# Two conditional layers on one core: the second hidden product of group 3 per sequence, its last product moved, and four small loads moved ahead of a large one

**Profiler page.** The page is one execution under the profiler, slowest core; times in us unless marked ns, Lnnn a source line. Parts: engine busy times, 40 slices in busy tenths (PEclk is TensorE's granted clock), DMA queues, the critical chain, the costliest instruction groups (busy, mean ns, idle before and its releaser), DMA issues.

```text
span 101.5 us, 3211 instructions
## 1 busy us (share of the span) xinstructions
PE 93.4 (92%) x766; PEld 88.3 (87%) x766; DVE 69.3 (68%) x276; ACT 67.3 (66%) x206; POOL 65.2 (64%) x133
## 2 busy tenths in 40 slices
PE   3989999999998799999999999999999999999910
PEld 3876758999887799999999999999999999999900
DVE  2153495969362967298838955398968988849891
ACT  0645775982977479958985777949966757857500
POOL 4009966499899299819990899239915984904350
PEclk9999999999999999999999999999999999999995
DMA  2999899899999777488764341625466523030311
GB/s 60 268 297 338 263 387 322 278 386 429 414 351 278 208 177 262 134 271 279 276 192 131 89 120 43 190 94 132 124 167 195 140 85 103 0 110 0 103 52 52
DMA packets 18309, 19.78 MB, mean 195 GB/s; under 512 B 1650, under 2 KB 13170, under 8 KB 18162
## 3 DMA queue, kind: packets, MB, share of 16 engines
q1 hardware_dynamic: 17856, 19.29, 60.2%
q10 hardware_dynamic: 434, 0.27, 1.1%
HBM read 17.45 MB, written 2.10 MB: 193 GB/s over the span
## 4 chain that ended last, share of the span: by engine, by line
PE 59%; SPq 19%; DMA 10%; issue 5%; DVE 3%; POOLq 1%; POOL 1%; DVEq 0%
PE p_out L478 23%; PE p_hid L458 23%; DMA w_first<-in_w_dram 10%; SPq L207 4%; PE p_lo L384 4%; PE p_last L431 4%; SPq L199 3%; SPq L170 3%; PE p_t L447 2%; SPq L212 2%; SPq L192 2%; PE p_t L366 1%; PE p_lo L419 1%; SPq L219 1%; SPq L236 1%
## 5 line engine op out<-in xcount | busy, mean ns | idle before, releaser
L633 ACT ACTIVATE hidT<-p_hid,b_hid 128x128 f32<-128x128 f32 x128 | 36.3, 388 | 8.8 <-PE p_hid L458 8.7
L458 PE MATMUL p_hid<-x1T,w_hid 128*128 128x128 f32 x256 | 33.9, 275 | 0.0
L458 PEld LDWEIGHTS p_hid<-x1T,w_hid 128*128 128x128 f32 x256 | 31.1, 192 | 0.1
L478 PE MATMUL p_out<-wo_sb,hidT 128*128 x216 | 28.6, 275 | 0.0
L478 PEld LDWEIGHTS p_out<-wo_sb,hidT 128*128 128x128 f32 x216 | 26.3, 192 | 0.0
L277 POOL TENSOR_TENSOR tok<-tok,b_last 128x128 f32<-128x128 f32 x32 | 13.5, 455 | 6.0 <-DMA b_last<-in_rows_dram 6.0
L303 POOL TENSOR_TENSOR tok<-tok,bo_row 128x128 f32<-128x128 f32 x32 | 14.0, 469 | 0.0
L782 DVE SCALAR_TENSOR_TENSOR tok<-tok,mv,g_row 128x128 f32<-128x128 f32 x32 | 12.9, 443 | 0.1
L312 POOL TENSOR_TENSOR rstd<-var,minus_half 128x2 f32<-128x2 f32 x15 | 10.8, 717 | 2.2
L742 DVE TENSOR_TENSOR tok<-p_last,tok 128x512 f32<-128x512 f32 x7 | 4.8, 686 | 10.4 <-PE p_last L431 5.7
L761 DVE TENSOR_SCALAR n_tok<-tok,mv,rstd 128x128 f32<-128x128 f32 x28 | 9.0, 383 | 3.1 <-POOL rstd L284 3.1
(11 more groups left out here) (93 smaller groups left out, 123.3 us busy)
## 6 DMA issues: line engine op xcount, KB each, us to landing
w_hid<-in_wi_dram SPq DMA_DIRECT2D x32, 256.0 KB, 4.0
wo_sb<-in_wo_dram SPq DMA_DIRECT2D x1, 2048.0 KB, 12.2
tok<-in_x_dram SPq DMA_DIRECT2D x7, 256.0 KB, 5.4
out_dram<-tok SPq DMA_DIRECT2D x7, 256.0 KB, 2.3
w_first<-in_w_dram SPq DMA_DIRECT2D x20, 64.0 KB, 3.5
wo_early<-in_wo_dram SPq DMA_DIRECT2D x4, 256.0 KB, 6.6
bo_row<-in_rows_dram SPq DMA_DIRECT2D x1, 512.0 KB, 6.7
g_row<-in_rows_dram SPq DMA_DIRECT2D x1, 512.0 KB, 5.7
```

Source lines behind the costliest of these rows:

```text
L458: mm = nc.tensor.matmul(p_hid[i % 2][:, k, :], w_hid[:, i % SLOTS, k * P:(k + 1) * P], x1T[:, i, :], start=True, stop=True)
L478: mm = nc.tensor.matmul(out_at, hidT[:, i % 2, k, :], second, start=(k == 0), stop=(k == KI - 1))
L633: nc.scalar.activation(hidT[:, i % 2, k, :], p_hid[i % 2][:, k, :], ACT.Gelu, bias=b_hid[:, bass.ds(e, 1), k]).then_inc(hidT_ready, 1)
```

**Old kernel.**

| what | value |
|---|---|
| time, median of 3 runs | 104.5 us (103.76 to 104.8) |
| profiled execution, its own time | 103.66 us |
| profiled execution, span of the trace | 101.5 us |
| busy: TensorE, weight loads | 93.4 us (92%), 88.3 us (87%) |
| busy: VectorE, ScalarE, GpSimd | 69.3, 67.3, 65.2 us |
| load of the table wo_sb, 2 MB, issue to landing | 12.2 us |
| loads of w_first, 64 KB each, issue to landing, shortest, median, longest | 1.9, 3.5, 9.8 us |
| DMA engines, 20 to 34 us: share of time, rate | 1.01, 363 GB/s |

**Computes.**

```python
# layer 0, by the condition of the sequence
out_nr  = gelu(x @ w1_nr + b1_nr) @ w2_nr + b2_nr            # c == 0
out_tsr = gelu(x @ w1_tsr + b1_tsr) @ w2_tsr + b2_tsr        # c == 1
h = gelu(x @ w1_sr + b1_sr)                                  # 256 wide
h = gelu(h @ w2_sr + b2_sr)
out_sr = h @ w3_sr + b3_sr                                   # c == 2
x = layernorm(x + where(c == 0, out_nr, where(c == 1, out_tsr, out_sr))) * gamma + beta
# layer 1, by the expert of the sequence: Wi is 128 x 512, Wo is 512 x 128
h = gelu(x @ Wi[expert] + bi[expert])
y = layernorm(h @ Wo[expert] + bo[expert] + x) * gamma[expert] + beta[expert]
```

**Patch.** Group 3 takes the form that group 4 and later have: its high product runs per sequence in the If of the middle product, around output(2), the transposes of x of group 4, hidden(4) and output(3); ScalarE's Gelu of it becomes four calls. hidden(5) is moved from the loop to a place ahead of the transposes of group 2, and group 3's last product to a place behind those transposes, directly ahead of group 4's first product. The four loads of group 4's first weights are issued ahead of the 2 MB table.

```diff
@@ sync engine
             load_x(4)
             load_w_hid(4, 2)
+            load_w_first(4)
             sp.dma_start(wo_sb[:], wo).then_inc(wo_loaded, 16)
             load_w_hid(6, 2)
-            load_w_first(4)
             load_x(5)
@@ tensor engine
-            def transpose_x(n, seqs=range(G), after_mid=False):
+            def transpose_x(n, seqs=range(G), after_mid=False, for_hi=False):
...
+                    if for_hi and j == 0:
+                        mm.then_inc(hi_done, 1)
...
-                done = 4 + G * (n - 4) + j
+                done = 3 + G * (n - 3) + j
...
             first_product(3)
-            high_product(3)
-            output(2, None)
+            high_and_middle_around(3, 0, c3, lambda alone: output(2, None, for_hi=alone))
             pe.wait_ge(x1T_copied, 4)
-            transpose_x(4)
-            mid_product(3, c3)
-            hidden(4, after_mid=True)
-            output(3, None)
+            high_and_middle_around(3, 1, c3, lambda alone: transpose_x(4, for_hi=alone))
+            high_and_middle_around(3, 2, c3, lambda alone: hidden(4, for_hi=alone))
+            high_and_middle_around(3, 3, c3, lambda alone: output(3, None, for_hi=alone))
+            hidden(5, after_mid=True)
             next_ex = load_tile_experts(1)
             next_branches = load_branches(4)
-            last_product(3, br3)
             pe.wait_ge(xT_copied, 6)
             transpose_n(2)
+            last_product(3, br3)
             for g in range(1, NG):
...
                     first_product(n)
-                    hidden(i + 1)
+                    if g > 1:
+                        hidden(i + 1)
@@ scalar engine
             gelu_lo(3)
-            gelu_hi(3)
+            gelu_hi_of(3, 0)
             gelu_hidden(3, ex[3])
+            gelu_hi_of(3, 1)
             copy_xT(4)
             _, ex = load_values(act, "act_ex", expert_of, G, G, E - 1)
+            gelu_hi_of(3, 2)
+            gelu_hidden(4, ex[0])
+            gelu_hi_of(3, 3)
             gelu_fin(3)
-            gelu_hidden(4, ex[0])
             copy_x1T(2)
+            gelu_hidden(5, ex[1])
...
-                    gelu_hidden(i + 1, ex[1])
+                    if g > 1:
+                        gelu_hidden(i + 1, ex[1])
```

More of the change, by code:

```diff
@@ L606, in gelu_hi_of @@
             def gelu_hi_of(n, j):
-                act.wait_ge(hi_done, 4 + G * (n - 4) + j + 1)
+                act.wait_ge(hi_done, 3 + G * (n - 3) + j + 1)
                 nc.scalar.activation(h_hi[:, n % 2, j, :], p_hi[:, j, :], ACT.Gelu, bias=cols0[:, SR_HI:SR_HI + 1]).then_inc(hi_ready, 1)
```

**Forecast.** TensorE was taken to bound the kernel: 0.88 us of wait and 0.5 us of products go, together 1.4 us, about 1.2 us returns as a new wait, net gain 0.2 us; expected 104.2 us, between 103.2 and 105.2.

**Outcome.** New time over old: 1.0106, so slower.

The kernel became slower by about 1%: 104.34 us, median of 21 runs (103.82 to 106.43), against 103.81 us for the kernel before in 21 runs (102.36 to 106.74). The ratio is 1.0106, with a 95% interval of 1.0074 to 1.0138.

The account below looks back on a forecast made before the run.

Parts of the forecast that it names:

- The wait for group 4's weights goes: At group 4's first product on TensorE: loaded ahead of the 2 MB table, the weights land long before, removing 0.88 us idle.
- Most of it comes back as a wait of 1.2 us ahead of group 3's transposes: TensorE has 4.9 us of work during group 3's 6.1 us normalisation chain, so it waits about 1.2 us.
- The chain to the end of the rows: From group 3's last product through VectorE and GpSimd to the n_tok rows: 6.1 us, not shortened by the change.
- the term for the per-sequence form: Group 3's 1.02 us high product runs only where the branch is 2; two sequences skip it, saving about 0.5 us.
- the remaining net gain of 0.2 us: Whole kernel: 1.4 us saved, most returning as the new wait; ScalarE's interleaved single-sequence Gelu calls may eat the 0.2 us.
- The way named as the strongest to slower: Two middle products each wait about 1.1 us for Gelu behind four hidden calls, delaying the last product and normalisation: 105.8 us.
- 4.9 us of work: TensorE's work before group 3's transposes: last and first products, two outputs, a hidden product at 0.9 each, x transposes 0.4.

**Why the prediction was wrong.**

It forecast 104.2 us and no change beyond 1%, a small gain if anything; the kernel became 1.06% slower. That the measured 104.34 us lies so near to 104.2 is luck: the forecast took 0.3 us off 104.5, the median of three runs, and in 21 runs the kernel before has a median of 103.81. The main cause: group 3's last product starts 1.78 us later, 7.86 us behind the group's first product in place of 6.08 us with the earlier loads alone (6.12 in the kernel before), and the transposes that read its normalised rows cannot start sooner than 6.27 us behind it. Those 6.27 us were the same in the changed kernel, with the earlier loads alone, and with the high product whole. TensorE therefore ran out of other work and waited 1.21 us, and the whole delay went to the end, since behind these transposes the two kernels take 62.98 and 62.97 us.

Point by point:

- "The wait for group 4's weights goes" was right. It was 0.88 us before and is gone after. With the loads moved and nothing else, the weights landed at 26.3 us in place of 33.4 and the stretch from group 3's first product to its transposes fell from 13.48 to 12.35 us in the trace, although the time of that kernel (ratio 1.0102, interval 0.9986 to 1.0217) does not show it to be faster. With the rest of the change in place, putting the loads back behind the table altered nothing (14.23 us against 14.13): the later first product finds its weights there either way.
- "Most of it comes back as a wait of 1.2 us ahead of group 3's transposes" was right in place and size: 1.21 us, for VectorE's normalised rows. The chain to the end of the rows was put at 6.1 us and measured 6.12 (35.06 to 41.18); the transposes start 0.15 us behind it, at 6.27.
- The step that failed is the term for the per-sequence form: half of the high product, 0.5 us, was taken off, and for ScalarE's interleaved Gelu calls no more than the remaining net gain of 0.2 us was allowed. Two sequences did run the high product, so that work went, but it was 0.42 us: the whole product held TensorE for 0.86 us (25.93 to 26.79 in the kernel before), not the 1.02 us of its row, which runs on under the next product, and two single ones hold it for 0.44. Between the blocks of the per-sequence form TensorE stood or branched for 1.19 us in five places (0.31 from 28.98 to 29.29, 0.11, 0.62 from 30.06 to 30.68, 0.07 and 0.08), where the old middle product had 0.37. This is 0.82 us more, against 0.42 saved. Most of it is waiting for ScalarE: the 0.31 us for the Gelu call of the first sequence, which takes no high product, and 0.46 of the 0.62 us for that of the second, which stood behind four others. The last product started 0.91 us later than the sum of the prediction had it (6.12 + 1.33 for the hidden product and the transposes put ahead - 0.5 = 6.95 us; measured 7.86), and the net gain of 0.2 us became the measured loss of 0.65 us in the two profiled stretches. With measured sizes the sum closes: 1.13 us for the weights and 0.42 for the products, less 0.82 for the gaps and 1.37 for TensorE's pause ahead of the transposes (39.96 to 41.33, of which the profile lists 1.21 as idle), is -0.64.
- The way named as the strongest to slower, a middle product that waits for its Gelu behind four hidden Gelu calls on ScalarE, is what happened, but once and for 0.46 us, not twice for 1.1 us each. The 105.8 us named for it was not worked out from these waits.

The Trainium skill, Advanced Engine Details and Errata, section Control Flow Timing, gives about 108 ns for a compare-and-branch and about 51 ns for an unconditional branch. The gaps of 0.07 to 0.11 us agree with that size.

Two limits stand almost at the same height. With the high product whole again, but the new order kept, the stretch was 13.68 us: the order alone costs 1.33 us against 12.35, because the last product stands behind 1.3 us more of TensorE's work. With the hidden product back in its old place and the per-sequence form kept, it was 14.19 us: the last product then waited 0.42 us for the final Gelu of the group on ScalarE. TensorE itself holds that Gelu back: it is released by the first product behind the group's middle products, and in the per-sequence form these end behind output(3) in place of ahead of hidden(4). This release moved from 4.29 us into the stretch with the earlier loads alone to 6.53 in the changed kernel, and the start of the final Gelu with it from 4.82 to 7.04; ScalarE stood idle for 0.23 us just before. By estimate from these rows an earlier release alone would let it start no more than 0.23 us sooner, since until then ScalarE works on hidden(4)'s four Gelu calls and a single one. So undoing one part alone gave back 0.45 us at most, and undoing both 1.78 us.

What the runs do not split exactly is the 1.1 us of the measured ratio (1.06% of 103.8). The two profiled stretches differ by 0.65 us, with the weights' wait in the one before; without that wait they would differ by 1.78 us. The measured loss lies between, as it would if the wait did not occur in every execution of the kernel before. Two numbers point that way. The weights behind the table landed at 33.4 us in the kernel before and at 33.6 in the changed kernel with the loads put back, although that stretch began 2.2 us later, so an execution that reaches the product 1 us later finds them there. And runs of the kernel before were as short as 102.36 us, 1.3 us below the profiled 103.66. One trace of that kernel cannot show this.

Also open is why the kernel with the earlier loads alone was not faster in time: its four runs took 103.62 to 104.65 us beside a median of 103.54 for the kernel before, and its one trace lost 1.85 us ahead of the stretch and gained 1.13 in it. No run separates chance in the start from a cost of the earlier loads there. Against such a cost stands one number: with the loads put back and the rest of the change kept, the shortest of four runs was 104.13 us, not below the shortest of the changed kernel, 103.82 us.

**What to carry to other kernels.**

Before a product is moved later on the busiest engine, read how long its result travels over the other engines, and count the work left until it is needed: here 6.27 us of travel against 4.9 us of work. A removed wait pays only to the next consumer whose input is not ready. And where a merged step is split into conditional pieces, count the waits for the engine that serves them, also for pieces that are not run, and see where the signal to the next step ends up: a saving of 0.4 us in products cost 0.8 us in gaps, and the Gelu that the next step waits for was released 2.2 us later.

**What the runs showed of the hardware.**

Not expected was the spread at the start. Two timelines of TensorE for the very first product, which no edit touches, first the changed kernel, then the one with the high product whole:

```profile
7.00 1.92 PE L386 MATMUL p_lo<-xT,w_first 128*128 128x128 f32 x8
```

```profile
6.83 1.06 PE L384 MATMUL p_lo<-xT,w_first 128*128 128x128 f32 x8
```

The same eight products take 1.92 or 1.06 us. In the changed kernel's trace the slow pace lasts to about 10.4 us, and from 13 us on its timeline runs about 2.2 us behind that of the kernel before (0.43 us of it lost ahead of these products, on loads of x); the kernel with the earlier loads alone had the same slow start in the trace of a run of 104.33 us. The pace of 1.71 us from one block to the next, against 0.89, is about half. The granted clock reads 1.00 in this stretch, so the rows do not name the lower of the two levels, 1.2 GHz, as the reason. The Trainium skill, TensorE: Matmul & The Clock Gate, part 1 on the clock gate, says that the point at which the clock rises at the start of a kernel differs from run to run of the same kernel, and that recorded clock events have been seen to be unreliable; the rows are compatible with both, and no run here shows more. The lesson is in the reading: with up to 2 us of chance in the start, differences of 0.1 to 1.8 us inside the kernel are better read as distances between two marks within one trace than as times of executions.
